# Linear attention with its denominators taken from running sums of the keys

## The edit

The extra columns of the values and of the state are gone (68 columns become 64). For each chunk, DVE takes the running sum of the transposed keys along the tokens, with one scan for two pairs of heads (four scans of 2 x 129 elements); the first column of each run is the sum carried over, and a factor of zero there starts the second run of a scan. A small copy puts the last column back as the carry for the next chunk. POOL multiplies the running sums by the queries (eight products of 128x128 per chunk), and PE sums them over the partitions with eight products against a matrix of zeros and ones. The unit `den` moves from behind the last numerator of its chunk to ahead of the first, and the divisions move from DVE to POOL. ACT waits for the scans before it overwrites the transposed keys.

```diff
-VW = D2 + 4
...
-        order += parts("num", c, 0) + parts("sc", c + 1, 0, 1) + parts("num", c, 1) + a
-        order += parts("num", c, 2) + parts("sc", c + 1, 2, 3) + parts("num", c, 3) + parts("den", c) + b
+        order += parts("den", c) + parts("num", c, 0) + parts("sc", c + 1, 0, 1) + parts("num", c, 1) + a
+        order += parts("num", c, 2) + parts("sc", c + 1, 2, 3) + parts("num", c, 3) + b
...
-    (3, ("num", 2, 2)), (4, ("num", 2, 3)), (5, ("den", 2, 0)), (6, ("U", 2, 0)), (7, ("U", 2, 1)),
-    (8, ("num", 3, 1)), ("cwT", ("num", 3, 3)), ("cw", ("den", 3, 0)),
+    (3, ("num", 2, 2)), (4, ("num", 2, 3)), (5, ("U", 2, 0)), (6, ("U", 2, 1)), (7, ("den", 3, 0)),
+    (8, ("num", 3, 1)), ("cwT", ("num", 3, 3)), ("cw", ("U", 3, 0)),
...
                 elif step == "den":
+                    pe.wait_ge(c_qz, PAIRS * (n + 1))
                     for i in range(2):
                         for q in range(4):
-                            pe.matmul(b[32 * q:32 * q + 4, 0:CH], S2[:, 2 * q + i, D2:VW], q2[mine][2 * q + i][:, t0],
-                                      start=(i == 0), stop=False)
-                        for h in range(2):
-                            for q in range(4):
-                                head = 2 * (2 * q + i) + h
-                                last = pe.matmul(b[32 * q:32 * q + 4, 0:CH], v2[:, c % 2, head, D2:VW],
-                                                 probs[:, c % 2, head, :], start=False, stop=(i == 1 and h == 1))
+                            last = pe.matmul(b[32 * q:32 * q + 4, 0:CH], den_sel[:, 2 - 2 * i:6 - 2 * i], Z2[2 * q + i],
+                                             start=(i == 0), stop=(i == 1))
...
-                            last = pe.matmul(b[64 * h:64 * h + 64, t * VW:(t + 1) * VW],
+                            last = pe.matmul(b[64 * h:64 * h + 64, t * D2:(t + 1) * D2],
                                              k2[:, c % 2, head * D2:(head + 1) * D2], v2[:, c % 2, head, :],
...
+                    wait(act, c_scan, 4 * (n - 1) + 2 * (m + 1))
                     act.activation(kT2[m], b[:, :].rearrange("p (q t) -> p q t", q=4),
...
+            def keep_carry(n, k):
+
+                sums = kT2_after[k // 2][:, k % 2 * 2:k % 2 * 2 + 2, 0]
+                dve.wait_ge(c_scan, 4 * n + k + 1)
+                if (n + 1) % (2 * NC) == 0:
+                    dve.memset(sums, 0.0).then_inc(c_carry, 1)
+                else:
+                    dve.tensor_copy(sums, ZZ[k].rearrange("p (r t) -> p r t", r=2)[:, :, CH]).then_inc(c_carry, 1)
...
-                if step == "num" and c and m in (1, 2):
-                    divide(g, c - 1, m - 1)
...
+                    wait(dve, c_carry, 4 * (n - 1) + m + 1)
+                    two = slice(m % 2 * 2 * (CH + 1), (m % 2 + 1) * 2 * (CH + 1))
+                    dve.tensor_tensor_scan(ZZ[m], keep[:, :], kT2_sums[m // 2][:, two], 0.0, ALU.mult, ALU.add)                       .then_inc(c_scan, 1)
+                    if m:
+                        keep_carry(n, m - 1)
+                    if m == 3:
+                        keep_carry(n, 3)
...
+            def query_sums(kind, g, par, c, m):
...
+                pool.wait_ge(c_carry, 4 * n + m + 1)
+                for p in (2 * m, 2 * m + 1):
+                    pool.tensor_tensor(Z2[p], Z2[p], q2[mine][p][:, t0], ALU.mult).then_inc(c_qz, 1)
+
+            def divide(g, c, k):
...
+                pool.tensor_tensor(yT2[k][:, :, c * CH:(c + 1) * CH],
+                                  yn[:, c % 2, quads, :, :].rearrange("p q h t -> p (q h) t"),
+                                  rb[c % 2][:, quads, :, :].rearrange("p q h t -> p (q h) t"),
+                                  ALU.mult).then_inc(c_yT, 1)
...
+                    if step == "sc":
+                        query_sums(kind, g, par, c, m)
+                    elif step == "num" and c and m in (1, 2):
+                        divide(g, c - 1, m - 1)
```

More of the change, by code:

```diff
@@ L431, in build @@
         x_lo = sb("x_lo", [P, 2, GROUP], F32R)
-        w0 = sb("w0", [P, 6, E])
+        w0_flat = sb("w0", [P, 6 * E + 2])
+        w0 = w0_flat[:, 0:6 * E].rearrange("p (k e) -> p k e", k=6)
         gb = sb("gb", [P, 2])
@@ L474, in build @@
         gate = sb("gate", [P, 2, GROUP])
-        S0 = sb("S0", [P, E])
-        upd = sb("upd", [P, E])
+        S0_upd = sb("S0_upd", [P, 2 * (CH + 1)])
+        S0, upd = S0_upd[:, 0:E], S0_upd[:, E:2 * E]
         o = arena4[:, 0:GROUP]
@@ L495, in build @@
         k2 = cst[:, C_MASK0:C_LAMQ].rearrange("p (b t) -> p b t", b=2)
-        v2_flat = sb("v2", [P, 2 * H2 * VW])
+        v2_flat = sb("v2", [P, 2 * H2 * D2])
         v2 = v2_flat[:, :].rearrange("p (b h w) -> p b h w", b=2, h=H2)
@@ L503, in build @@
             "p b h (q w) -> p b h q w", w=32)[:, :, :, :, 0:D0]
-        kT2_half = sb("kT2_half", [P, GROUP])
-        kT2 = [t.rearrange("p (r t) -> p r t", r=PAIRS // 2) for t in (arena[:, 11648:12160], kT2_half[:, :])]
-        S2 = sb("S2", [P, PAIRS, VW])
+        kT2_half = sb("kT2_half", [P, GROUP + 4])
+        kT2_sums = [arena[:, 11648:12164], kT2_half[:, :]]
+        kT2_after = [t.rearrange("p (r t) -> p r t", r=PAIRS // 2) for t in kT2_sums]
+        kT2 = [t[:, :, 1:CH + 1] for t in kT2_after]
+        S2 = sb("S2", [P, PAIRS, D2])
+        Z_extra, keep = sb("Z_extra", [P, 2 * (CH + 1)]), sb("keep", [P, 2 * (CH + 1)])
+        ZZ = [arena[:, 3072:3330], Z_extra[:, :], S0_upd[:, :], w0_flat[:, 4 * E:6 * E + 2]]
+        Z2 = [ZZ[p // 2][:, p % 2 * (CH + 1) + 1:(p % 2 + 1) * (CH + 1)] for p in range(PAIRS)]
+        den_sel = sb("den_sel", [P, 6])
         den2 = sb("den2", [P, CH])
@@ L600, in build @@
         c_den = sem("c_denominator_step")
+        c_scan, c_carry, c_qz = sem("c_running_sum_ready"), sem("c_carry_ready"), sem("c_query_sum_products_ready")
         c_empty = {"er": c_er, "v": c_v, "kT": c_kT, "mask": c_mask, "den": c_den, "add": c_add}
@@ L907, in unit2 @@
                             rows = slice(64 * h, 64 * h + 64)
-                            pe.matmul(bank[4 + h][64 * i:64 * i + 64, o_], S2[rows, 2 * m + i, 0:D2],
+                            pe.matmul(bank[4 + h][64 * i:64 * i + 64, o_], S2[rows, 2 * m + i, :],
                                       q2[mine][2 * m + i][rows, t0], start=True, stop=False)
@@ L916, in unit2 @@
                             head = 2 * (2 * m + i) + h
-                            last = pe.matmul(bank[4 + h][64 * i:64 * i + 64, o_], v2[:, c % 2, head, 0:D2],
+                            last = pe.matmul(bank[4 + h][64 * i:64 * i + 64, o_], v2[:, c % 2, head, :],
                                              probs[:, c % 2, head, :], start=False, stop=True)
@@ L950, in main2 @@
                         pe.wait_ge(d_w2, 112)
-                        pe.wait_ge(init_s2, 7)
+                        pe.wait_ge(init_s2, 8)
                         pe.wait_ge(f_h[0], NG * NPAIR[0])
@@ L1183, in unit2 @@
                     h0 = 8 * (m - 2)
-                    act.activation(v2[:, c % 2, h0:h0 + 8, 0:D2], b[:, :].rearrange("p (h d) -> p h d", d=D2),
+                    act.activation(v2[:, c % 2, h0:h0 + 8, :], b[:, :].rearrange("p (h d) -> p h d", d=D2),
                                    ACT.Copy).then_inc(c_v, 1)
                 else:
+                    wait(act, c_scan, 4 * (n - 1) + 2 * (m + 1))
                     act.activation(kT2[m], b[:, :].rearrange("p (q t) -> p q t", q=4),
@@ L1426, in unit2 @@
                                       tri[:, None, :].to_broadcast([P, 4, CH]), ALU.mult).then_inc(c_mask, 1)
+                    if n == 0 and m == 0:
+                        dve.wait_ge(init_s2, 6)
+                    if m % 2 == 0:
+                        dve.wait_ge(c_kT, 2 * n + m // 2 + 1)
+                    wait(dve, c_carry, 4 * (n - 1) + m + 1)
[5 more added lines that the diff above has]
+                        keep_carry(n, 3)
                 elif step == "den":
@@ L1437, in unit2 @@
                     else:
-                        dve.tensor_tensor(own, own, b[:, 0:4 * VW].rearrange("p (q w) -> p q w", q=4),
+                        dve.tensor_tensor(own, own, b[:, 0:4 * D2].rearrange("p (q w) -> p q w", q=4),
                                           ALU.add).then_inc(c_add, 1)
@@ L1565, in tail @@
                 n, rn, i = tails(stage, g), routes(stage, g), stage // 2
-                if k in ("y0", "y1"):
-                    divide(g, NC - 1, int(k[1]))
-                elif k == "ave":
+                if k == "ave":
                     dve.wait_ge(a_var, g + 1)
@@ L1674, in prepare2 @@
                 pool.memset(sg[1][:, :, :, :], 0.0).then_inc(init_s2, 1)
[L1675 to L1679, removed]
+                pool.memset(den_sel[:, :], 0.0).then_inc(init_s2, 1)
+                pool.memset(keep[:, :], 1.0).then_inc(init_s2, 1)
+                pool.wait_ge(init_s2, 3)
```

(26 more changed lines are left out.)

## The program it belongs to

```
q, k = elu(x @ Wq) + 1, elu(x @ Wk) + 1
v = x @ Wv
# per head, over the tokens in order
S = S + outer(k_t, v_t)
z = z + k_t
num = q_t @ S
den = q_t . z + 1e-6
y_t = num / den
out = y @ Wo          # added to x, then a layer norm
```

## Where the time went without the edit

| what | before |
|---|---|
| median of 3 runs | 1408.26 us (1406.56 to 1414.17) |
| the profiled execution | 1408.64 us, span 1406.9 us |
| PE busy over the span | 1313.0 us (93%) |
| DVE busy | 861.0 us (61%) |
| ACT busy | 628.7 us (45%) |
| POOL busy | 382.7 us (27%) |
| granted TensorE clock, mean | 0.98 |
| chain that ended last, by engine | PE 73%, DVE 13%, issue 7%, ACT 3%, POOL 3%, DMA 1% |

### One profiled run, no edit

The page is one execution under the profiler, slowest core; times in us unless marked ns, Lnnn a source line. Parts: engine busy times, 40 slices in busy tenths (PEclk is TensorE's granted clock), DMA queues, the critical chain, the costliest instruction groups (busy, mean ns, idle before and its releaser), DMA issues.

```text
span 1406.9 us, 28336 instructions
## 1 busy us (share of the span) xinstructions
PE 1313.0 (93%) x11314; PEld 945.9 (67%) x11314; DVE 861.0 (61%) x2073; ACT 628.7 (45%) x1140; POOL 382.7 (27%) x350
## 2 busy tenths in 40 slices
PE   6988898789999999999999999999999996899997
PEld 4656666567777777767766666666666674577775
DVE  4677777687655655555447575747475747555553
ACT  4433334254554555465435353535353433344443
POOL 1111211165565555640000000000000000356564
PEclk9999999899999999999999999999999998999999
DMA  7000000100000000000211010111020111000000
GB/s 254 2 1 1 1 2 1 46 1 2 0 1 0 1 0 1 1 1 25 74 43 47 23 48 23 44 27 45 25 46 25 39 36 46 1 8 16 8 16 15
DMA packets 27802, 35.05 MB, mean 25 GB/s; under 512 B 4016, under 2 KB 25528, under 8 KB 26936
## 3 DMA queue, kind: packets, MB, share of 16 engines
q1 hardware_dynamic: 27672, 33.25, 8.4%
HBM read 29.05 MB, written 4.19 MB: 24 GB/s over the span
## 4 chain that ended last, share of the span: by engine, by line
PE 73%; DVE 13%; issue 7%; ACT 3%; POOL 3%; DMA 1%; DVEq 0%; POOLq 0%; SPq 0%; ACTq 0%
PE bank L715 12%; PE bank L717 11%; PE bank L716 11%; PE bank L917 4%; PE bank L1015 4%; PE bank L764 4%; PE bank L895 4%; PE bank L908 3%; PE bank L975 3%; PE bank L848 3%; PE bank L936 2%; PE bank L969 2%; PE bank L881 2%; PE bank L929 2%; DVE top L1507 1%
## 5 line engine op out<-in xcount | busy, mean ns | idle before, releaser
L1387 DVE TENSOR_TENSOR ft<-fs,bank 128x512 f32<-128x512 f32 x192 | 132.1, 688 | 185.2 <-PE bank L717 183.3
L1155 ACT ACTIVATE fs<-bank 128x512 f32<-128x512 f32 x208 | 124.4, 598 | 265.9 <-PE bank L717 265.9
L1618 POOL TENSOR_TENSOR h_lo<-y_or_h,h_hi 128x512 fp32r<-128x512 f32 x144 | 185.6, 1291 | 195.6 <-ACT h_hi L1077 195.2
L717 PE MATMUL bank<-x_hi_r,w_lo 128*128 128x512 f32 x480 | 189.9, 396 | 0.0
L1180 ACT ACTIVATE fs<-bank 128x512 f32<-128x512 f32 x128 | 76.7, 599 | 174.8 <-PE bank L717 174.7
L1425 DVE TENSOR_TENSOR probs<-bank,cst 128x512 f32<-128x512 f32 x128 | 82.2, 685 | 70.7 <-PE bank L895 70.4
L1300 DVE TENSOR_TENSOR probs<-bank,cst 128x512 f32<-128x512 f32 x128 | 85.1, 687 | 63.9 <-PE bank L764 62.7
L1612 POOL TENSOR_TENSOR x_lo<-XT,x_hi_r 128x512 fp32r<-128x512 f32 x24 | 30.8, 1285 | 339.2 <-ACT x_hi_r L1067 339.2
L717 PEld LDWEIGHTS bank<-x_hi_r,w_lo 128*128 128x128 f32 x480 | 90.5, 189 | 21.5
L1618 POOL TENSOR_TENSOR h_lo<-probs,h_hi 128x512 fp32r<-128x512 f32 x64 | 82.9, 1295 | 76.9 <-ACT h_hi L1077 76.8
L715 PE MATMUL bank<-x_hi_r,w_hi 128*128 128x512 f32 x208 | 92.3, 444 | 3.6 <-DVE probs L1387 2.6
(11 more groups left out here) (233 smaller groups left out, 2969.8 us busy)
## 6 DMA issues: line engine op xcount, KB each, us to landing
arena<-den_rows SPq DMA_DIRECT2D x32, 256.0 KB, 5.3
w_ffn<-den_rows SPq DMA_DIRECT2D x32, 256.0 KB, 5.5
w_ffn<-in_w SPq DMA_DIRECT2D x1, 3264.0 KB, 20.9
den_rows<-rden SPq DMA_DIRECT2D x32, 64.0 KB, 1.5
out<-XT SPq DMA_DIRECT2D x8, 256.0 KB, 2.1
XT<-in_x SPq DMA_DIRECT2D x1, 1792.0 KB, 9.0
w_ffn<-in_w SPq DMA_DIRECT2D x1, 1728.0 KB, 12.9
arena<-in_w SPq DMA_DIRECT2D x1, 1536.0 KB, 6.6
```

The source lines that it names most:

```text
L717: return pe.matmul(out_, w_rest, x, start=False, stop=stop)
L1155: act.activation(fs[:, s % 2, :], bank[s % 2][:, :], ACT.Silu).then_inc(f_s[i], 1)
L1387: dve.tensor_tensor(dst, fs[:, s % 2, :], bank[2 + s % 2][:, :], ALU.mult).then_inc(f_t[i], 1)
L1618: pool.tensor_tensor(h_lo[:, s % 3, :], fh[s % 3], h_hi[:, s % 3, :].bitcast(F32), ALU.subtract).then_inc(f_hl[i], 1)
```

## A guess before measuring

TensorE was taken to bound the third stage: 28 us of denominator matmuls plus 1 to 2 us of state products gave a ceiling of about 30 us. 1408.3 - 30 + 6 for waiting is 1384 us, range 1374 to 1398.

## On the chip

Slower: a run takes 7.5% more time than it did.

The kernel became slower: 1517.89 us (median of 4 runs, 1506.4 to 1519.06) against 1409.63 us before (4 runs, one more than in the table above), a ratio of 1.0747 with a 95% interval of 1.0686 to 1.0807. The profiled execution took 1518.23 us, with a span of 1516.4 us and a mean granted clock of 0.943.

What follows compares the result with a forecast made beforehand.

Steps and rivals of the forecast that it cites:

- 28 us to be saved on the denominators' matmuls: Third stage, TensorE: sixteen matmuls from probabilities (0.88 us per chunk) go, eight others stay (0.55 us); 28 us over 32 chunks.
- That fits too: GpSimd, third stage: eight products and two divisions add some 6 us in a chunk of 17, said to fit.
- the danger at the projection: Later divisions on GpSimd may hold up the output projection by about a microsecond in each of eight groups.
- 6 us for waiting: Taken off the 30 us ceiling: denominators needing mask, scan, copy and product in turn, first chunk, and divisions delaying output projection.
- off the path on average: VectorE, third stage: gains 0.4 to 2 us per chunk, ends below three quarters busy, so does not set the time.
- The price of a scan: VectorE, 258 elements: 0.35 us at the 512-element mask's rate, 0.69 us at half that rate; no profile row had one.
- The rival named: VectorE, full while routing, gives the last scan late; TensorE waits 1.5 us per denominator, 48 us, about 1426 us; slower 0.07.
- the first chunk as the one with hardly any slack: First chunk of the third stage: hardly any slack for the denominators' chain; part of the 6 us subtracted.

## Looking back

### Why the prediction was wrong

It said 1384 us, faster with a chance of 0.86; the kernel took 1517.89 us instead of 1409.63, a ratio of 1.0747.

**What stops TensorE, and what leaves it.** The prediction held that the second attention ran at TensorE's pace, with 28 us to be saved on the denominators' matmuls. This was nearly right. Before, TensorE was busy 68.94 of 70.48 us in a group. After, the denominators of a chunk took 0.62 us in the chain of waits instead of 1.43 (0.55 was expected), which is 26 us in 32 chunks. With the products moved behind the last numerator and each scan replaced by a fill with ones (the denominators are then not the sums that are wanted), a group's busy time was 66.85 us at a granted clock of 0.98, 2.1 us less than before at 1.00.

**"That fits too", the step that failed.** The work given to GpSimd was judged by its sum, about 6 us in a chunk of 17 us. The sum was fair: GpSimd was busy for 29.8 us in a group of four chunks, or 7.5 us a chunk, of which 2.65 us a group were there before the change, and it was idle for the rest of the group's 84.1 us. But in the trace its instructions start in the order of its queue. The products of the next chunk's queries were placed between the scores, ahead of the power of -0.5 for the layer norm and ahead of the divisions for the output projection. They wait for VectorE's copies, which wait for scores that TensorE is still to make. So in a steady group GpSimd stood idle for 2.90 us with the variance ready, rstd began 4.5 us late, and TensorE stood for 3.7 us at the layer norm and 3.9 us at the output projection in a group. **This order is the main cause of the loss: with the same work in GpSimd's queue, only with the products moved behind the last numerator, the kernel took 1446.26 us instead of 1517.89, which is 72 of the 108 us lost.** With the scans replaced by fills in both, the move was worth 54 us (1466.30, one run, to 1412.52). The prediction had seen the danger at the projection, but at a microsecond per group, and had not looked at the power of -0.5 at all, which was on the same queue before the change.

**The waits were priced as waits.** After a wait of 3.7 us TensorE worked for 5.4 us at a granted clock of 0.50, and after the wait of 3.9 us at the output projection for 4.6 us: four output-projection matmuls took 3.78 us there instead of 1.72 before the change. So TensorE's busy time in a group rose to 70.55 us at a mean clock of 0.93; with the products moved it was 66.93 us at 0.98. The prediction subtracted 6 us for waiting in the whole kernel; TensorE's idle time grew by 12.1 us in one group (from 1.5 to 13.6 us), and this second price came on top.

**VectorE "off the path on average".** The price of a scan was within the range given (0.35 to 0.69 us): 0.684 us for 258 elements where nothing held it up, as long as a mask of 512 (0.685). The Trainium skill (DVE: opcode table, instruction layouts, handler registers and perf-mode slots, section 6, Datapath and trigger behaviour) says that the scan runs at half throughput; the trace agrees, with that pair of numbers. VectorE's busy time in a group went from 43.05 to 52.42 us, 2.3 us a chunk where 0.4 to 2 was expected, and the average of 62% is indeed under three quarters. But where VectorE also routes it has hardly any gaps (busy 18.80 of 21.00 us in a quarter of a group, against 14.43 of 18.00 before the change), and what stands behind the scans there, the state's addition above all, comes late. With the products moved and the scans replaced by fills (0.27 us each) as well, the time was 1412.52 us instead of 1446.26: a scan in place of a fill costs another 34 us.

**VectorE and GpSimd side by side.** The prediction added up each engine's work as if the other weren't there. With the products moved and cut to 2 columns the kernel took 1427.71 us, 19 us less than with whole products, with the same instructions on VectorE, which was busy for 22 us less (931.5 against 953.8). VectorE's operations on two SBUF tiles took up to 1.44 us (0.68 alone) and 1.36 us (0.29 alone) while GpSimd worked on a division. The Trainium skill (SBUF — State Buffer, Who interferes with whom) says that a VectorE instruction with two SBUF inputs contends with a GpSimd instruction that reads SBUF. The same page (the Trainium skill, SBUF — State Buffer, Summary: rules for kernel authors) says that the second of such a pair to issue is blocked until the first finishes. The trace agrees: the two stretched operations ended 0.55 and 0.16 us after the GpSimd division beside them, less than either takes alone, and masks, with one operand in PSUM, stayed at 0.68 us on average.

**The rival named.** The prediction's way to the other side was a late VectorE that makes TensorE wait at every denominator, 1426 us. The late VectorE was there, but the denominators were mostly not the place: in a steady group they waited 0.4 us, and the power, the divisions and the state had the waits. At the ends of the stage they did wait, 4.7 us in the first chunk and 9.2 us in the last: the prediction had named the first chunk as the one with hardly any slack.

**What stays open.** With the products moved and fills in place of the scans, the kernel takes as long as before the change (ratio 1.0005, 0.9984 to 1.0025), although TensorE has less to do. Its group has 4.2 us of idle time, of which 3.4 us are waits for the state on VectorE (1.3 us before). Over the stage, waits for the state come to 21.7 us against 7.9 before, and the denominators of the first and the last chunk wait 3.3 and 5.0 us. GpSimd's interference is a likely part of the late state: the operation that took up to 1.44 us took 0.87 us on average in that run and 0.69 us before. But VectorE also has more to do even with fills (48.06 us in a group against 43.05), and no run took GpSimd's work away with the scans out, so the shares stay open. Moving both products and divisions to VectorE, with the scans kept, removed the waits for GpSimd but for 0.7 us, and that operation took 0.68 us on average; the kernel took 1468.29 us (one run), and TensorE waited for VectorE instead: 18.1 us for the state and 16.3 us for masks.

### What to carry to other kernels

Before work goes to an engine with much idle time, read what already stands in its queue and who waits for that: an early instruction that waits for a later result holds up what stands behind it, here on an engine that was busy for 40% of the span. Place the new work behind the instructions that the bottleneck waits for, and check the order by walking from each of the bottleneck's waits to the queue of the engine it waits for. When two engines share the work on SBUF tiles, add up their times in the stretch where both are needed, not over the stage.

### What was not expected of the hardware

A wait of 3.7 us cost TensorE well over its length: it worked at a granted clock of 0.50 for 5.4 us behind it, which is 2.7 us of work lost, and four output-projection matmuls behind a wait of 3.9 us took 3.78 us against 1.72. A power of -0.5 over 128x4 on GpSimd took 1.0 us at the least and up to 1.39 us, and in the second attention of the kernel before, without any scan, 1.38 us on average; a product of 128x128 took 0.40 us at the least and up to 0.94 us.
